# Unmasked attention with each head in 32 rows of the array instead of 64, and the second pair of maximum products of a step issued twice

## What was changed

A head has 32 rows instead of 64: the four heads of a group lie side by side in one buffer [P, L] instead of two by two in [P, 2, L]. The row with the maximum is row 31 of each head instead of row 63; the maximum products read 31 rows and the scores 32. The second max unit of each step (pair 1) issues its two products twice, into the same banks with the same operands, and signals after the last. The row of ones is placed by four transfers per buffer instead of two, and the buffers and the fills are half as large.

```diff
-    HR = 64
+    HR = 32
     KM = HR - 1
     KS = HR
...
-        q = [sb(f"q{i}", [P, 2, L], F32R) for i in range(NB)]
-        k = [sb(f"k{i}", [P, 2, L], F32R) for i in range(NB)]
-        ones = sb("ones", [1, 2, L])
+        q = [sb(f"q{i}", [P, L], F32R) for i in range(NB)]
+        k = [sb(f"k{i}", [P, L], F32R) for i in range(NB)]
+        ones = sb("ones", [1, L])
...
-                            row = HR * (j % 2) + HD2 * n
-                            sp.dma_start(dst[row:row + HD2, j // 2, :].bitcast(F32),
+                            row = HR * j + HD2 * n
+                            sp.dma_start(dst[row:row + HD2, :].bitcast(F32),
                                          src[g, j * HD2:(j + 1) * HD2, :]).then_inc(operands_in[buf], 16)
...
-                for half in range(2):
-                    row = HR * half + KM
-                    sp.dma_start(k[buf][row:row + 1, :, :].bitcast(F32), ones[:, :, :]).then_inc(ones_in, 16)
+                for j in range(GH):
+                    row = HR * j + KM
+                    sp.dma_start(k[buf][row:row + 1, :].bitcast(F32), ones[:, :]).then_inc(ones_in, 16)
...
-                for jj in range(2):
-                    own = slice(HR * jj, HR * jj + KM)
-                    last = pe.matmul(ps_m[:, w % NW, jj, :], q[buf][own, pair, at],
-                                     k[buf][own, pair, kk * HALF:(kk + 1) * HALF], start=True, stop=True)
+                for jj in range(2) if pair == 0 else (0, 1, 0, 1):
+                    own = slice(HR * (2 * pair + jj), HR * (2 * pair + jj) + KM)
+                    last = pe.matmul(ps_m[:, w % NW, jj, :], q[buf][own, at],
+                                     k[buf][own, kk * HALF:(kk + 1) * HALF], start=True, stop=True)
                 last.then_inc(max_made, 1)
...
-                own = slice(HR * (j % 2), HR * (j % 2) + KS)
-                pe.matmul(ps_s[:, m % NS, :], k[buf][own, j // 2, kt * P:(kt + 1) * P],
-                          q[buf][own, j // 2, ch * HALF:(ch + 1) * HALF],
+                own = slice(HR * j, HR * j + KS)
+                pe.matmul(ps_s[:, m % NS, :], k[buf][own, kt * P:(kt + 1) * P],
+                          q[buf][own, ch * HALF:(ch + 1) * HALF],
                           start=True, stop=True).then_inc(scores_ready, 1)
...
-            pool.memset(ones[:, :, :], 1.0).then_inc(filled, 1)
+            pool.memset(ones[:, :], 1.0).then_inc(filled, 1)
             for i in range(NB):
-                pool.memset(q[i][:, :, :].bitcast(F32), 0.0).then_inc(filled, 1)
-                pool.memset(k[i][:, :, :].bitcast(F32), 0.0).then_inc(filled, 1)
+                pool.memset(q[i][:, :].bitcast(F32), 0.0).then_inc(filled, 1)
+                pool.memset(k[i][:, :].bitcast(F32), 0.0).then_inc(filled, 1)
```

More of the change, by code:

```diff
@@ L1067, in place_max @@
                 for j in range(GH):
-                    row = HR * (j % 2) + KM
-                    sp.dma_start(q[g % NB][row:row + 1, j // 2, ch * HALF:(ch + 1) * HALF].bitcast(F32),
+                    row = HR * j + KM
+                    sp.dma_start(q[g % NB][row:row + 1, ch * HALF:(ch + 1) * HALF].bitcast(F32),
                                  rows[j:j + 1, h % 2, :]).then_inc(max_in, 16)
@@ L1167, in _ @@
                 max_pair(u)
-            pe.wait_ge(ones_in, 16 * 2 * NB)
+            pe.wait_ge(ones_in, 16 * GH * NB)
             for n in range(STEPS):
```

## What the kernel has to compute

```python
q = (x @ Wq + bq).reshape(bsz, seq, H, HD).transpose(0, 2, 1, 3)     # bsz 4, seq 1024, H 16, HD 8
k = (x @ Wk + bk).reshape(bsz, seq, H, HD).transpose(0, 2, 1, 3)
v = (x @ Wv + bv).reshape(bsz, seq, H, HD).transpose(0, 2, 1, 3)
...
scores = jnp.einsum('bhqd,bhkd->bhqk', q, k) / sqrt(HD)
attn = jax.nn.softmax(scores, axis=-1)
ao = jnp.einsum('bhqk,bhkd->bhqd', attn, v)
```

## Baseline

| | |
|---|---|
| time, median of 3 runs | 2315.14 us (2314.97 to 2317.89) |
| the profiled execution, its own time | 2316.17 us |
| its span in the trace | 2314.4 us |
| mean granted clock of TensorE | 0.939 |
| PE busy | 2049.4 us (89%) |
| DVE busy | 1574.2 us (68%) |
| ACT busy | 1249.4 us (54%) |
| POOL busy | 570.2 us (25%) |
| first maximum product to last value products | about 1055 to 1830 us |

### One profiled run, no edit

One profiled execution on the slowest core, in us unless ns is written; L12 is line 12 of the kernel. 1 busy time (PEld: TensorE's weight loads), 2 busy tenths in 40 slices (PEclk: granted clock), 3 DMA queues, 4 the chain that ended last, 5 costly groups with the idle time before them and its releaser, 6 DMA issues. The chain is left out here.

```text
span 2314.4 us, 35514 instructions
## 1 busy us (share of the span) xinstructions
PE 2049.4 (89%) x12848; PEld 1177.8 (51%) x12848; DVE 1574.2 (68%) x3062; ACT 1249.4 (54%) x2370; POOL 570.2 (25%) x589
## 2 busy tenths in 40 slices
PE   5759999999999984746999999999999699999997
PEld 3335555555555543522333333333333289999997
DVE  3457888888888863756888888888888234444443
ACT  2314555555555551112777777777777546555664
POOL 0005777778778782121000000000000000000000
PEclk9758999999999996865999999999999889999999
DMA  6752222322322103561110011000100100000000
GB/s 190 227 154 61 64 51 65 70 51 58 77 51 52 47 15 125 219 235 47 36 35 24 24 31 39 24 24 27 44 24 1 53 10 15 15 15 15 15 10 14
DMA packets 62826, 136.23 MB, mean 59 GB/s; under 512 B 12825, under 2 KB 30593, under 8 KB 62145
## 3 DMA queue, kind: packets, MB, share of 16 engines
q1 hardware_dynamic: 62656, 134.03, 19.4%
HBM read 78.89 MB, written 54.53 MB: 58 GB/s over the span
## 5 line engine op out<-in xcount | busy, mean ns | idle before, releaser
L1229 DVE TENSOR_REDUCE f_part_max<-f_ps_m 128x2 f32<-128x1024 f32 x512 | 602.3, 1220 | 147.3 <-PE f_ps_m L1117 144.8
L1209 ACT ACTIVATE f_probs<-f_ps_s 128x512 f32<-128x512 f32 x1024 | 529.0, 605 | 182.2 <-PE f_ps_s L1146 182.2
L865 ACT ACTIVATE a_probs<-a_ps_s 128x512 f32<-128x512 f32 (+3 forms) x768 | 351.8, 491 | 357.2 <-PE a_ps_s L741 252.0
L886 DVE TENSOR_REDUCE a_part_max<-a_ps_w 128x1 f32<-128x512 f32 (+3 forms) x768 | 385.3, 550 | 96.5 <-PE a_ps_w L688 74.8
L592 POOL TENSOR_TENSOR a_sums<-a_sums,a_probs 128x512 f32<-128x512 f32 (+3 forms) x384 | 376.4, 1009 | 15.3 <-ACT a_probs L865 13.7
L1146 PE MATMUL f_ps_s<-f_q,f_k 64*128 64x512 f32 x1024 | 353.2, 472 | 10.4 <-ACT f_probs L1209 6.2
L1146 PEld LDWEIGHTS f_ps_s<-f_q,f_k 64*128 64x128 f32 x1024 | 142.0, 185 | 337.1 <-ACT f_probs L1209 257.7
L739 PE MATMUL a_ps_s<-a_many,a_one 97*128 97x512 f32 (+3 forms) x768 | 302.9, 415 | 8.1 <-DMA a_many<-a_rows 3.2
L686 PE MATMUL a_ps_w<-a_one,a_many 96*128 96x512 f32 (+3 forms) x768 | 283.9, 412 | 27.7 <-DMA a_one<-k1h 20.8
L1159 PE MATMUL f_ps_o<-f_probs,f_v 128*32 128x512 f32 x2048 | 273.3, 606 | 0.0
L2046 PE MATMUL e_ps_y<-e_w,e_hid 128*128 128x128 f32 x2048 | 239.4, 275 | 0.0
(11 more groups left out here) (183 smaller groups left out, 2044.8 us busy)
## 6 DMA issues: line engine op xcount, KB each, us to landing
a_many<-q1h SPq DMA_DIRECT2D x32, 512.0 KB, 6.6
q1h<-q_hi SPq DMA_DIRECT2D x16, 512.0 KB, 2.7
q1l<-q_lo SPq DMA_DIRECT2D x16, 512.0 KB, 3.7
a_many<-q1l SPq DMA_DIRECT2D x16, 512.0 KB, 8.6
y<-a_y SPq DMA_DIRECT2D x32, 256.0 KB, 2.0
m_y<-y SPq DMA_DIRECT2D x4, 2048.0 KB, 7.9
v<-m_v_ext SPq DMA_DIRECT2D x4, 2048.0 KB, 8.2
f_v<-v SPq DMA_DIRECT2D x16, 512.0 KB, 3.2
```

The lines of the kernel that those rows point to most:

```text
L865: nc.scalar.activation(probs[:, k % NP, j, lo:HALF], ps_s[:, (GH * k + j) % NS, lo:HALF], ACT.Exp, scale=scale).then_inc(exp_done, 1)
L886: dve.reduce_max(part_max[:, i, j, kk:kk + 1], ps_w[:, bank, 0:width], AX.X).then_inc(work_free, 1)
L1209: nc.scalar.activation(probs[:, n % NP, j, :], ps_s[:, m % NS, :], ACT.Exp, scale=scale).then_inc(exp_done, 1)
L1229: dve.reduce_max(part_max[:, h % 2, i, 2 * pair:2 * pair + 2, kk], ps_m[:, place["max", u] % NW, :, :], AX.X).then_inc(max_taken, 1)
```

## Timing with the edit

Run time stayed within half a per cent, up by 0.27%.

| | before | changed |
|---|---|---|
| time, median of 20 runs | 2314.95 us (2307.84 to 2319.57) | 2320.77 us (2308.16 to 2327.84) |
| ratio, 95% interval | | 1.0027 (1.0015 to 1.0039) |
| the profiled execution, its span | 2314.4 us | 2312.9 us |
| mean granted clock | 0.939 | 0.930 |

The changed kernel is slower by 0.27%, about 5.8 us. The profiled execution's span is 1.5 us shorter than the one before because the stages ahead, which the change doesn't touch, ended 6.6 us earlier in it (the first fill of the unmasked attention starts at 1031.28 us against 1037.92) and those behind took 0.8 us less. So the comparison has to be made inside the stage.

A forecast was written before the change was run, and what follows sets the result against it. Ordinary steps were taken as bound by a two-engine loop: first scores, first exponential, fourth scores, value products. Transposes (7.7 us less) and fills (2.6 less, about 1.2 back) gave about 9 us less: 2306 us, between 2294 and 2335.

The forecast's parts named there:

- the strongest counter-case: Unmasked attention: granted clock halves in one step of eight, 32 steps, 45 us more, about 2350 us; chance of slower 0.23.
- The quantity that it named: Unmasked attention: overlapping streams leave TensorE's array streaming for a smaller share of a step, which could lower the granted clock.
- The ordinary step: Unmasked attention, ordinary steps: they keep their length; the second issue, about 0.2 us of streaming, fits ahead of the fourth scores.
- The gain at the transposes: Unmasked attention, 64 transposes: max products started beside the scores come perhaps 0.12 us sooner, 7.7 us in all.
- The start: Start of the unmasked attention: three fills of 1.79 us halve, 2.6 us less; two more transfers give back about 1.2.

## Looking back

### Why the prediction was wrong

- **The main cause is the granted clock in the last 11 steps, which have no max products.** With heads of 32 rows it fell from 1.00 to 0.50 9 to 10 us after the last max product (one of the products that find the queries' maxima) and stayed there to the end of the stage; the kernel before held 1.00. A step went from 2.67 to 4.12 us, and the stretch from the last max product to the end of the stage from 33.8 to 47.2 us, 13.4 us more. With one unused product over all 128 rows added to each of these steps the clock held, the stretch took 33.5 us and the kernel 2306.87 us instead of 2320.77, 0.3% under the kernel before (ratio 0.9970, interval 0.9956 to 0.9984). That is the change's own gain, set free.
- **The failed step is the one on the clock.** The prediction left the clock out of its sum, at nothing and without a reason, and kept its loss as the strongest counter-case, pictured as one step in eight of the whole stage (32 steps at 1.4 us, 45 us in all). The price was right, 1.45 us a step, and the place wrong: the middle held 1.00 throughout, and the loss came in most of the last 11 steps, 13.4 us in all. The place to look was where the max products run out: what keeps the array in use there is only scores and value products, and the change halves the rows of the scores.
- **The quantity that it named doesn't explain the loss.** It spoke of streams that overlap and so fill a smaller share of a step. They do overlap more in the last steps. But with the third scores issued twice there, one behind the other, the products had the timing of the kernel before (PE records for 4.50 of 5 us at full clock, 4.49 before), and the clock still fell: 2319.15 us. What was left different was 32 rows a product instead of 64. Issued three times, they lost the clock in the one traced execution, and the median, 2311.98 us, lies between those with and without the loss; so longer streaming may help in part. Which property of the products the chip weighs, rows or something that goes with them, no run tells.
- **The ordinary step was right.** It was to keep its length, set by the loop from first scores through the first exponential and the fourth scores to the value products: 2.66 us before and after. The second issue of the max products fits into it.
- **The gain at the transposes was right in mechanism and under-sized.** Max products that start with the first scores instead of behind them bring VectorE's reduction forward by 0.16 to 0.17 us, where 0.12 was estimated, and each of the 62 steps with transposes in the middle became 0.17 us shorter (3.70 to 3.53 us and 3.67 to 3.50), 10.5 us in all. From first scores to last max product the stage took 704.1 instead of 715.3 us, 11.2 us less, where 7.7 were forecast. The kernel with the max products issued once has steps of the same lengths, so it is the layout that gains.
- **The start had the wrong sign.** Halved fills did bring the first operand load forward: 5.3 us after the first fill instead of 6.6. But the first max product came 18.0 us after the first fill instead of 16.9, since the last operands landed later behind their issue (their last load was issued 14.9 us after the first fill before and 13.6 after); why wasn't tried. Then VectorE waited for the doubled products, which stream at half clock ahead of the first scores: 29.0 us instead of 26.4. Together 3.7 us more, where 1.4 less were forecast. Issuing them once there shortened that stretch to 26.3 us and won nothing in all (2306.83 against 2306.87 us); in its trace the clock rose later.
- Sum of the measured terms: -11.2 + 13.4 + 1.1 + 2.6 = 5.9 us, beside 5.8 us by the medians. The forecast was 9 us faster. That 2320.77 us still lies between the stated 2294 and 2335 us is owed to the width of the range, which had been drawn for another loss.

The second issue of the max products looks like waste and may not be: without it the median was 2329.43 us, beside 2319.99 us with it, and its traced execution, the slowest of six, stayed at half clock for 80 us after the first scores. Six executions each, with overlapping ranges, don't settle it.

### What to carry to other kernels

When matmuls are packed into fewer rows of TensorE's array, look at the granted clock in each part of a loop, above all its first and last passes, where one kind of product is missing; the mean over the middle says nothing of them. If the clock falls and another engine's wait leaves room, one unused product over all rows can hold it at no cost, as it did here: 11 of them turned a kernel 0.27% slower into one 0.3% faster. Compare stage by stage when untouched stages vary by more than the change is worth.

### What the runs showed of the hardware

- How long products stream doesn't settle the granted clock alone; the rows that they use, or something that goes with them, count too. In the last steps the kernel with 32-row heads and the third scores issued twice had PE records for 4.50 of 5 us at full clock and fell to 0.50 within the next 1.3 us; the kernel with 64-row heads, its products at the same places of a step, had 4.49 and then 3.97 and held 1.00. The Trainium skill ("TensorE: Matmul & The Clock Gate", section "What's actually happening") has two levels for this clock, half and full, set by how busy TensorE has lately been. The traces agree on the two levels, as the windows settle at 0.50 and 1.00. If busy is read as time alone, they disagree, and the measurement decides: the same share of time lost the clock in one kernel and held it in the other.
- Products in different row groups do start together: 0.01 us apart (1415.83 and 1415.84), where two products over the same 64 rows were 0.33 us apart. That is the concurrency that the same page of the Trainium skill describes in "Part 3: Packing small matmuls — row/col tiling".
- The clock's rise at the start of a stage can be late, and it varies between executions. It came 7 us after the first scores in the traces of the kernel before and of the changed one, and 21 us after in the latest trace with doubled max products. With 32-row heads and the max products issued once it came 82 us after, in one traced execution; whether the single issue is the cause isn't shown.
- The operand loads, of the same size, kept the DMA engines busier with the new layout: the main queue's packets took 21.4% of the engines' span instead of 19.4%, and `f_v`, 512 KB, landed in 4.9 us instead of 3.2. Why wasn't tried. Outside the start hardly anything waited for a transfer: scores waited for the maxima's rows (`f_q<-f_rows`) 2.5 us in three waits, 1.7 us in two before.
